# Second network's attention from logits in both layouts, and one token group prepared ahead of the first network's pipeline

## The chip, the cores and the metric

The kernel runs on one core of a Trainium2 chip. The metric is the device time of one execution in microseconds (us). Engines are named as in the profile: PE (TensorE matmuls), PEld (its weight loads), DVE (VectorE), ACT (ScalarE), POOL (GpSimd), SP (SyncE, which issues most of the DMAs here).

## The reference, cut to what matters

```python
# x, ctx: (32, 64, 256).  First network, K = 128, 16 heads, two rounds i = 1, 2 on the same ctx:
h = layer_norm(x)
q, k, v = h @ wq_i + bq_i, ctx @ wk_i + bk_i, ctx @ wv_i + bv_i     # 256 -> 16 * 128
k, v = concat([k, bias_k_i]), concat([v, bias_v_i])                 # 65 keys
x = x + softmax(q k^T / sqrt(128)) v @ wo_i + bo_i
x = x + gelu(layer_norm(x) @ w_fc1 + b_fc1) @ w_fc2 + b_fc2         # after both rounds
# Second network, 16 heads of 16:
q = x @ q_w + q_b                                                   # 64 queries per batch
k, v = split(concat([ctx, x]) @ kv_w + kv_b)                        # 128 keys per batch
attn = where(mask over the 64 ctx keys, q k^T / 16, -inf)
y = softmax(attn) v @ out_w + out_b + x
out = gelu(rmsnorm(y) @ mlp_w1 + b1) @ mlp_w2 + b2 + x
```

## The kernel before, in words

The 2048 tokens are 16 tiles of 128, in G = 4 groups of 512. Products that need precision are three matmuls of rounded high and low parts (`three`, L185 to L187): SRC_HI and SRC_LO hold ctx (half 0) and the normed x (half 1), turned so that features lie on partitions; W, WHI and WLO hold a weight set (a pair of heads: wq, wk, wv, wo), in two buffers.

The first network is one block (from L264). Each engine runs its own program; semaphores are the only order between engines. After a preparation come 64 slots plus 2: slot n handles group n % 4 and pair of heads n // 4 (of 16, eight per round). In a slot PE projects queries and keys (`project`), applies the output projection of slot n - 2, turns a normed group where one is due (`norm_turn`), projects values, forms logits (L404, K = 128 rows by 64 columns), and weighs the values of slot n - 1 (L419, 64 rows by 64 columns). Query projections wait for `norm.lo`, the low part of the normed group, which POOL makes (`norm_lo`, L180). POOL's order in a slot is: normed rows (L129), then in every slot with n % 4 = 2 `split`, which makes the low parts of the next weight set (L313 to L323, and `row`, L306), then `norm_lo`, then the shift of the values (L349). DVE's order in such a slot is: maximum and subtraction of the logits, low part of the context, `round_set` (L631, needs the next weight set in W), the norm's reciprocal and shift (L115, L121), then the rest of the softmax.

The preparation (POOL's `split(0, 0)` and `norm_lo`, PE from L478, ACT `ctx_round`, DVE `ctx_rest`) turns and splits all four ctx groups and norms, turns and splits groups 0, 1 and 2 of x; group 3 is normed at the end of slot 0 and turned in slot 1. ctx groups land in V[0] and V[1], each twice; weight sets 0 and 1 are loaded among them.

The second network's projections are one block (L870 to L983). It begins with POOL memsets (L878 to L882) and three small DVE instructions (L914 to L916) on which PE's first transposes (L945) wait. Its attention is the next block (L1022 to L1164): 64 steps, two per batch of 64 queries. In a step POOL expands the queries of 8 heads with a mask so that each head keeps its own 16 of 128 rows (QE, L1033); PE forms logits with queries on partitions (L1055, four of 128 x 128) and adds the mask (L1059), DVE takes the maximum (L1134) and subtracts it (L1139), ACT takes the exponential (L1123), PE turns the weights (L1069, four transposes), ACT copies them (L1104), PE weighs the values (L1081, 64-column tiles, two heads side by side), DVE divides (L1146, L1151). Every second step PE turns the result (L1090), ACT adds the bias (L1119), DVE and POOL split it (L1156, L1040). An fp32 matmul shows as two records. A batch leaves 59 records of PE: 16 of L1055, 2 of L1059, 8 of L1069, 32 of L1081 and 1 of L1090.

Then come the output projection with the norm, and a multilayer network.

## Time and profile before

| | us |
|---|---|
| median of 3 runs (1383.22 to 1383.46) | 1383.3 |
| the profiled execution | 1383.66 |
| its span, first to last instruction | 1381.7 |
| PE busy | 1311.4 (95%) |
| DVE, ACT, POOL busy | 881.0, 605.8, 603.3 |

The span is what the trace covers; 1.96 us of the execution lie outside it. Times in rows count from the span's start. A slot of the first network takes 13.63 us in the steady stretch. PE's idle time lies in few places, and the view of waits names what ended each.

### The profile page before, as it was taken

The numbers are of one execution on the slowest core, as the hardware profiler recorded it, in microseconds if no ns is written. First come the engines' busy times: TensorE is split into PE (matmuls) and PEld (weight loads), VectorE is DVE, ScalarE is ACT, GpSimd is POOL, SyncE is SP. The second block draws the span as 40 slices with busy tenths as digits, with TensorE's granted clock in tenths as the row PEclk, the third lists the DMA queues.
The fourth block names the chain that finished last, engine by engine and source line by source line (L and its number), as shares of the span: only waits on it lengthen the run. The fifth ranks groups of instructions, "written<-read, shape, count | busy, mean of one in ns | idle before, by whom it ended". The sixth has DMA issues, their size and how long they took to land. (4 is left out here: it accounts for less than half of the span.)

```text
span 1381.7 us, 33156 instructions
## 1 busy us (share of the span) xinstructions
PE 1311.4 (95%) x14427; PEld 1181.0 (85%) x14427; DVE 881.0 (64%) x1764; ACT 605.8 (44%) x1047; POOL 603.3 (44%) x553
## 2 busy tenths in 40 slices
PE   3999999999999999999999999978989999996898
PEld 3889898989899988998989898967887899996787
DVE  6566667676767975676766767775223588886322
ACT  3543434343443763434343434354214266666421
POOL 4524244244144771433424414557550055555654
PEclk8999999999999999999999999999999999999999
DMA  7011011010010110101101101001000000002000
GB/s 246 2 40 40 2 39 40 1 39 14 28 40 2 39 40 1 40 1 40 39 2 39 40 1 39 2 1 28 1 8 1 0 2 2 3 2 65 5 31 31
DMA packets 31764, 35.91 MB, mean 26 GB/s; under 512 B 956, under 2 KB 29188, under 8 KB 31620
## 3 DMA queue, kind: packets, MB, share of 16 engines
q1 hardware_dynamic: 31394, 33.70, 7.6%
q8 instruction: 114, 1.87, 0.5%
q14 instruction: 30, 0.24, 0.1%
q10 hardware_dynamic: 226, 0.10, 0.0%
HBM read 31.70 MB, written 2.10 MB: 24 GB/s over the span
## 5 line engine op out<-in xcount | busy, mean ns | idle before, releaser
L349 POOL TENSOR_TENSOR V<-V,DV 128x512 f32<-128x512 f32 x128 | 163.1, 1280 | 439.7 <-ACT V L528 433.8
L185 PE MATMUL bank<-SRC_HI,WHI 128*128 128x512 f32 x576 | 235.7, 409 | 7.5 <-PEq L265 4.3
L187 PE MATMUL bank<-SRC_HI,WLO 128*128 128x512 f32 x576 | 228.7, 397 | 0.0
L610 DVE STREAM_TRANSPOSE PRT<-PR 32x256 f32<-32x256 f32 x512 | 223.4, 436 | 8.3
L186 PE MATMUL bank<-SRC_LO,WHI 128*128 128x512 f32 x576 | 228.4, 396 | 0.0
L528 ACT ACTIVATE V<-bank 128x512 f32<-128x512 f32 x128 | 76.6, 598 | 252.3 <-PE bank L187 252.2
L566 DVE TENSOR_REDUCE mx<-logits 128x8 f32<-128x520 f32 x64 | 44.7, 699 | 193.0 <-PE logits L404 192.7
L185 PE MATMUL bank<-WHI,CHI 128*128 128x256 f32 x512 | 144.9, 283 | 4.6 <-DVE CLO L590 4.6
L185 PE MATMUL bank<-WHI,SRC_HI 128*128 128x256 f32 x512 | 144.5, 282 | 0.0
L186 PE MATMUL bank<-WLO,CHI 128*128 128x256 f32 x512 | 144.3, 282 | 0.0
L187 PE MATMUL bank<-WHI,CLO 128*128 128x256 f32 x512 | 144.2, 282 | 0.0
L186 PE MATMUL bank<-WLO,SRC_HI 128*128 128x256 f32 x512 | 144.1, 281 | 0.0
L187 PE MATMUL bank<-WHI,SRC_LO 128*128 128x256 f32 x512 | 143.5, 280 | 0.0
L185 PEld LDWEIGHTS bank<-SRC_HI,WHI 128*128 128x128 f32 x576 | 109.7, 190 | 33.6 <-POOL SRC_LO L180 7.9
L187 PEld LDWEIGHTS bank<-SRC_HI,WLO 128*128 128x128 f32 x576 | 109.2, 190 | 25.3
L186 PEld LDWEIGHTS bank<-SRC_LO,WHI 128*128 128x128 f32 x576 | 109.8, 191 | 21.7
L521 ACT ACTIVATE KT<-bank,PB 128x512 f32<-128x512 f32 x128 | 88.0, 688 | 88.0 <-PE bank L187 88.0
L313 POOL TENSOR_TENSOR WLO<-W,WHI 128x512 fp32r<-128x512 f32 x68 | 92.3, 1388 | 61.3 <-DVE WHI L631 61.3
L621 DVE TENSOR_TENSOR X<-X,bank 128x512 f32<-128x512 f32 x128 | 86.1, 686 | 42.9 <-PE bank L187 39.1
L510 ACT ACTIVATE CHI<-bank 128x512 fp32r<-128x512 f32 x128 | 69.6, 596 | 92.0 <-PE bank L419 91.5
L517 ACT ACTIVATE QT<-bank,PB 128x512 f32<-128x512 f32 x128 | 87.5, 687 | 45.9 <-PE bank L187 45.9
L185 PEld LDWEIGHTS bank<-WHI,CHI 128*128 128x128 f32 x512 | 97.2, 190 | 7.6 <-DVE CLO L590 4.9
(169 smaller groups left out, 3069.7 us busy)
## 6 DMA issues: line engine op xcount, KB each, us to landing
W<-in_wall SPq DMA_DIRECT2D x18, 1024.0 KB, 5.4
VROW<-in_vrow SPq DMA_DIRECT2D x18, 256.0 KB, 6.3
V<-in_ctx SPq DMA_DIRECT2D x4, 512.0 KB, 6.0
X<-in_x SPq DMA_DIRECT2D x4, 512.0 KB, 6.9
mlp_w<-in_w SPq DMA_DIRECT2D x2, 1024.0 KB, 7.4
out<-X SPq DMA_DIRECT2D x4, 512.0 KB, 2.9
BO<-in_borow SPq DMA_DIRECT2D x1, 256.0 KB, 6.5
W<-in_qw SPq DMA_DIRECT2D x1, 256.0 KB, 4.2
```

The costliest lines, as they stand in the source:

```text
L185: e.matmul(dst, a_hi, b_hi, start=start, stop=False, **kw)
L186: e.matmul(dst, a_hi, b_lo, start=False, stop=False, **kw)
L187: return e.matmul(dst, a_lo, b_hi, start=False, stop=stop, **kw)
L313: i = e.tensor_tensor(WLO[a][:, j, :, :], W[a][:, j, :, :], WHI[a][:, j, :, :].bitcast(F32), ALU.subtract)
L349: e.tensor_tensor(vs, vs, DV[a][:, :].unsqueeze(1).to_broadcast([P, 2, 2 * K]), ALU.add).then_inc(v_shift, 1)
L510: e.activation(of_batch(CHI, b), by_tile(b), ACT.Copy).then_inc(c_hi, 1)
L517: e.activation(QT[:, h, :], PROJ[h][:, :], ACT.Identity, bias=PB[a][:, 0, h:h + 1]).then_inc(q_out, 1)
L521: e.activation(KT[:, h, :, 0:S], PROJ[2 + h][:, :].rearrange("p (q k) -> p q k", k=S), ACT.Identity, bias=PB[a][:, 1, h:h + 1]).then_inc(k ...
L528: e.activation(V[n % 2][:, 2 * j:2 * j + 2, :], PROJ[j][:, :].rearrange("p (t n) -> p t n", n=256), ACT.Copy).then_inc(v_out, 1)
L566: e.tensor_reduce(mx[:, :].rearrange("p (h t) -> p h t", h=2), logit, AX_X, ALU.max).then_inc(mx_done, 1)
L610: i = e.transpose(PRT[b * S + z:b * S + z + 32, :, y:y + 32], PR[b * S + y:b * S + y + 32, :, z:z + 32])
L621: e.tensor_tensor(xs, xs, bank[3 + j][:, :].rearrange("p (t n) -> p t n", n=256), ALU.add).then_inc(x_settled, 1)
```

## The change: what it does

Start of the first network. x and ctx of group 0 are loaded first, then weight set 0, then the other groups without a wait; ctx groups 2 and 3 land in the buffer W[1], so weight set 1 is loaded only when ctx group 3 has been turned. Only group 0 of ctx and x is prepared ahead. Slot 0 projects keys before queries and turns ctx group 1 and x group 1 in between; ctx groups 2 and 3 are turned ahead of `scores` in slots 0 and 1. Groups 2 and 3 of x are normed at the end of slots 0 and 1 and turned in slots 1 and 2. DVE makes the low parts of wk and wq of set 0, POOL those of wv and wo, with `norm_lo` of group 0 between the two. POOL's order in later slots is unchanged. The rows of v biases are loaded under a semaphore of their own, and not for the last two weight sets.

Second network's projections. The mask is loaded on two rows and once more turned (`maskt`, made into the column bias MB); ONE and MA get a second row; DVE makes NI (the identity times -1) and HM4.

Its attention. One step per batch instead of two. Heads are taken four to a half of the partitions (HM4), so QE has 2 x 4 x 64 elements, made once per batch. `by_row` forms the logits with queries on partitions in 64-row tiles, halves alternating between two banks, only for DVE's maximum (one reduction over 1024 elements). The 128 x 128 block of maxima is transposed (TURN) and copied by ACT (TS). `by_column` forms the logits again with keys on partitions (64-row tiles, 256 wide) and adds minus the maxima with NI as weights; ACT takes the exponential of 1024 elements with the mask as bias and writes the turned weights themselves. The subtraction on DVE, the eight transposes of weights, their copies and the copy of V (L1110) are gone; the values' matmuls stay. PE's order in a step is by_row(s), by_column(s - 2), TURN(s - 1), transpose of the result (s - 5), values (s - 3).

```diff
-        bank = [es.enter_context(nc.psum_tensor(f"bank{i}", [P, 512], F32)) for i in range(5)]
+        bank01 = es.enter_context(nc.psum_tensor("bank01", [P, 2, 512], F32))
+        bank23 = es.enter_context(nc.psum_tensor("bank23", [P, 2, 512], F32))
+        bank4 = es.enter_context(nc.psum_tensor("bank4", [P, 512], F32))
         logits = es.enter_context(nc.psum_tensor("logits", [P, 2, 512], F32))
-        bank += [None, None, es.enter_context(nc.psum_tensor("bank7", [P, 512], F32))]
+        bank7 = es.enter_context(nc.psum_tensor("bank7", [P, 512], F32))
+        bank = [bank01[:, 0, :], bank01[:, 1, :], bank23[:, 0, :], bank23[:, 1, :], bank4, None, None, bank7]
...
-            CB = PROJ[0:2], bank[3:5]
-            cin = V
+            CB = PROJ[0:2], bank[3:5], PROJ[2:], PROJ[2:]
+            NB0 = logits[:, 0, :], logits[:, 1, :]
+            cin = [V[0][:, :, :], V[1][:, :, :]] + [W[1][:, 2 * i:2 * i + 2, :, :].rearrange("p j c n -> p (j c) n")
+                                                    for i in range(2)]
...
+                    load_x(0)
+                    load_ctx(0)
+                    load(0, 0)
+                    load_x(1)
+                    load_ctx(1)
+                    load_ctx(2)
+                    load_x(2)
+                    load_ctx(3)
+                    load_x(3)
+                    e.dma_start(BO[:, :, :].rearrange("p l d -> p (l d)"), borow.partition_broadcast(P)).then_inc(bo_in, 16)
+
+                    e.wait_ge(ctx_turned, G * DC)
                     load(1, 1)
...
+                        if m == 0:
+
+                            e.wait_ge(vec_copied, 1)
+                            e.tensor_copy(PB[a][:, :, :], PH[:, :, 0:2]).then_inc(pb0_set, 1)
+                        for j in range(4) if m else (2, 3):
                             i = e.tensor_tensor(WLO[a][:, j, :, :], W[a][:, j, :, :],
                                                 WHI[a][:, j, :, :].bitcast(F32), ALU.subtract)
-                        e.wait_ge(w_in[a], 16 * (m - a) + 32)
-                        e.tensor_tensor(DV[a][:, :], VROW[a][:, 0, :], VROW[a][:, 1, :], ALU.subtract)
+                            if m == 0 and j == 2:
+                                i.then_inc(w0_v, 1)
+                                norm_lo(e, norm, 0, 0)
...
+
+                                e.wait_ge(ctx_lo, DC)
+                                e.wait_ge(w0_lo, 1)
+                                for h in range(2):
+                                    project(n, 1, 0, k_done, k_out, h)
+                                e.wait_ge(w0_lo, 2)
                             if n % PER < G:
...
+                                turn_ctx(1)
+                            if n == 1:
+                                e.wait_ge(w_split, 1)
+                            if 1 <= n <= 2:
+
+                                e.wait_ge(ctx_lo, (n + 2) * DC)
...
+                            if n <= 1:
+
+                                e.wait_ge(norm.scaled, (n + 2) * DC)
+                                turn_ctx(n + 2)
...
+                    turn_ctx(0)
+                    norm_turn(e, norm, 0, 0, NB0)
...
+                        if n == 0:
+                            norm_rstd(e, norm, 0, 1)
+                            norm_apply(e, norm, 0, 1)
+                            ctx_rest(1)
+                        elif turned(n) is not None:
                             norm_rstd(e, norm, *turned(n))
...
+                            if n <= 1:
+                                e.wait_ge(x_in[n + 2], 16)
+                            else:
                                 e.wait_ge(x_settled, 2 * u + 2)
                             norm_stats(e, norm, *normed(n))
+                        if n <= 1:
+                            ctx_rest(n + 2)
 
...
+                    norm_rstd(e, norm, 0, 0)
+                    norm_apply(e, norm, 0, 0)
...
-                    e.wait_ge(x_in[G - 1], 16)
+                    round_set(0, 0)
+                    e.wait_ge(w_hi, 1)
+                    for j in (1, 0):
+                        e.tensor_tensor(WLO[0][:, j, :, :], W[0][:, j, :, :], WHI[0][:, j, :, :].bitcast(F32),
+                                        ALU.subtract).then_inc(w0_lo, 1)
+                    e.wait_ge(x_in[1], 16)
+                    norm_stats(e, norm, 0, 1)
...
+                        e.memset(MB[:, :], 0.0).then_inc(mbi_set, 1)
+                        for a in range(2):
+                            e.memset(NMX[a][:, :, :], 0.0).then_inc(one_set, 1)
+                        e.wait_ge(v_one, 1)
+                        e.wait_ge(ma_set, 1)
+                        e.wait_ge(mbi_set, 1)
+                        for a in range(2):
+                            e.wait_ge(one_set, 3 + a)
+                            e.memset(ONE[a * S:a * S + 1, :], 1.0).then_inc(one_set, 1)
...
+                        e.tensor_scalar(NI[:, :], ident[:, :], -1.0, None, ALU.mult)
+                        e.wait_ge(hm_set, 1)
+                        e.tensor_tensor(HM4[:, :], HM[:, 0:GH // 2], HM[:, GH // 2:GH], ALU.add)
...
+                ROWS, COLS, TURN, ATTN, ATT = bank01, bank23, bank4, logits[:, 0, :], bank7
+                LT, LC, LP, LN, LA, LR = 1, 2, 3, 4, 5, 6
...
+                                e.tensor_tensor(QE[s % 4][:, :, :, :],
+                                                QL[:, :, (s ^ 1) * S:((s ^ 1) + 1) * S].unsqueeze(2).to_broadcast([P, DC, HQ, S]),
+                                                HM4[:, :].unsqueeze(1).unsqueeze(3).to_broadcast([P, DC, HQ, S]),
...
+                        def by_row(b):
+                            e.wait_ge(qe_set, b + 1)
+                            if b >= 1:
+                                e.wait_ge(mxl_done, b)
+                            for m in range(DC):
+                                for r in range(2):
+                                    for t in range(2):
+                                        i = 2 * m + r
+                                        e.matmul(ROWS[:, t, i * NK:(i + 1) * NK], QE[b % 4][HALF[t], m, 2 * r:2 * r + 2, :],
+                                                 KL[HALF[t], m, b, :], start=(i == 0), stop=False, skip_group_check=True)
+                            for t in range(2):
+                                i = e.matmul(ROWS[:, t, :].rearrange("p (j k) -> p j k", k=NK)[:, :, HALF[b % 2]],
+                                             ONE[HALF[t], :], MA[HALF[t], b, :].unsqueeze(1).to_broadcast([S, 4, S]),
+                                             start=False, stop=True, skip_group_check=True)
+                            i.then_inc(row_done, 1)
+                        def by_column(b):
+                            e.wait_ge(ts_out, b + 1)
+                            if b >= 1:
+                                e.wait_ge(expl_done, b)
+                            for m in range(DC):
+                                for t in range(2):
+                                    e.matmul(COLS[:, t, m * 256:(m + 1) * 256], KL[HALF[t], m, b, :],
+                                             QE[b % 4][HALF[t], m, :, :], start=(m == 0), stop=False, skip_group_check=True)
+                            for j in range(4):
+                                for t in range(2):
+                                    i = e.matmul(COLS[:, t, j * NK:(j + 1) * NK],
+                                                 NI[HALF[t], t * S + j:t * S + j + 1].to_broadcast([S, P]),
+                                                 TS[b % 2][HALF[t], :], start=False, stop=(j == 3), skip_group_check=True)
+                            i.then_inc(col_done, 1)
...
+                        for s in range(B + LR):
+                            if runs(s, 0):
+                                by_row(s)
+                            if runs(s, LC):
+                                by_column(s - LC)
+                            if runs(s, LT):
+                                b = s - LT
+                                e.wait_ge(mxl_done, b + 1)
+                                if b >= 1:
+                                    e.wait_ge(ts_out, b)
+                                e.transpose(TURN[:, 0:P], NMX[b % 2][:, :, :].rearrange("p t j -> p (t j)"),
+                                            ident[:, :]).then_inc(turn_done, 1)
+                            if runs(s, LA):
+                                b = s - LA
+                                e.wait_ge(an_done, b + 1)
+                                if b >= 1:
+                                    e.wait_ge(at_out, 2 * b)
+                                e.transpose(ATT[:, 0:P], AN[b % 2][:, :, :].rearrange("p j d -> p (j d)"),
+                                            ident[:, :]).then_inc(at_done, 1)
+                            if runs(s, LP):
+                                b = s - LP
+                                e.wait_ge(expl_done, b + 1)
+                                if b >= 1:
+                                    e.wait_ge(an_done, b)
+                                for m in range(DC):
+                                    for j in range(4):
+                                        for h in range(2):
+                                            q = (j // 2) * 512 + m * 256 + (2 * (j % 2) + h) * S
+                                            i = e.matmul(ATTN[HALF[h], (4 * m + j) * VW:(4 * m + j + 1) * VW],
+                                                         PT[b % 2][:, q:q + S], VL[:, b, 8 * m + 2 * j + h, :],
+                                                         start=True, stop=True)
...
+                        for s in range(B + LR):
+                            if runs(s, LC):
+                                b = s - LC
+                                e.wait_ge(col_done, b + 1)
+                                if b >= 2:
+                                    e.wait_ge(al_done, b - 1)
+                                e.activation(PT[b % 2], COLS[:, :, :].rearrange("p t n -> p (t n)"), ACT.Exp,
+                                             scale=1.0 / DH, bias=MB[:, b:b + 1]).then_inc(expl_done, 1)
+                            if runs(s, LT):
+                                b = s - LT
+                                e.wait_ge(turn_done, b + 1)
+                                if b >= 2:
+                                    e.wait_ge(col_done, b - 1)
+                                e.activation(TS[b % 2][:, :], TURN[:, 0:P], ACT.Copy).then_inc(ts_out, 1)
...
+                                e.tensor_reduce(NMX[s % 2][:, :, 0:4],
+                                                ROWS[:, :, :].rearrange("p t (j k) -> p t j k", k=NK), AX_X,
+                                                ALU.max).then_inc(mxl_done, 1)
```

## Rows read from the trace of the kernel before

**Rows 1.** Waits of PE: engine, tile and line, what it waited for, us, times, longest.
```profile
PE bank L154 <- DVE XN L145: 11.1, 2, 6.2
...
PE bank L945 <- DVE swap L915: 4.7, 1, 4.7
...
PE bank L185 <- POOL SRC_LO L180: 3.3, 1, 3.3
```
**Rows 2.** Windows: stretch, length, busy of PE, PEld, DVE, ACT, POOL (records), clock, DMA.
```profile
44.73:56.32 11.59, 10.81 (x90) 9.21 (x89) 6.92 (x15) 8.44 (x13) 6.05 (x8) 1.00 0.00 1
...
495.48:509.99 14.51, 14.51 (x177) 13.18 (x177) 10.51 (x20) 10.89 (x17) 12.29 (x13) 1.00 0.00 1
509.99:528.24 18.25, 15.00 (x169) 13.26 (x168) 9.26 (x17) 5.65 (x10) 8.86 (x10) 0.91 0.24 74
528.24:541.87 13.63, 13.63 (x169) 12.31 (x169) 9.14 (x18) 5.52 (x9) 2.55 (x3) 1.00 0.01 1
```
**Rows 3.** Timeline of the start: start us, us, engine, line, operation.
```profile
9.38 0.42 DVE L91 BATCH_NORM_STATS2 st<-X 128x6 f32<-128x256 f32 x1
...
11.42 0.20 ACT L110 ACTIVATE sd<-ms 128x4 f32<-128x4 f32 x1 [1.40 <-DVE ms L98]
...
18.62 4.95 POOL L313 TENSOR_TENSOR WLO<-W,WHI 128x512 fp32r<-128x512 f32 x4 [16.59 <-DVE WHI L631]
...
27.84 2.49 POOL L180 TENSOR_TENSOR SRC_LO<-HT,SRC_HI 128x512 fp32r<-128x512 f32 x2
```
**Rows 4.** DMA issues from 0 to 3 us: count, KB, us to landing.
```profile
W<-in_wall SPq DMA_DIRECT2D x1, 1024.0 KB, 7.5
V<-in_ctx SPq DMA_DIRECT2D x1, 512.0 KB, 4.5
```
**Rows 5.** DMA issues from 26 to 33 us, the queue otherwise empty.
```profile
W<-in_wall SPq DMA_DIRECT2D x1, 1024.0 KB, 5.3
```
**Rows 6.** Timeline of DVE, slot 34.
```profile
499.61 1.22 DVE L631 CAST WHI<-W 128x2048 fp32r<-128x2048 f32 x1
```
**Rows 7.** Timeline of PE, into slot 35.
```profile
515.49 0.80 PE L185 MATMUL bank<-SRC_HI,WHI 128*128 128x512 f32 x1 [3.25 <-POOL SRC_LO L180]
```
**Rows 8.** Windows of the second network's attention: its start, a steady stretch, all.
```profile
1104.70:1108.80 4.10, 4.06 (x21) 3.87 (x22) 3.47 (x5) 0.83 (x2) 4.10 (x4) 0.59 0.00 0
1120.00:1240.00 120.00, 120.00 (x1585) 108.76 (x1584) 96.80 (x240) 82.63 (x187) 66.40 (x81) 1.00 0.01 2
1104.70:1252.70 148.00, 145.68 (x1888) 131.77 (x1888) 117.65 (x290) 99.32 (x225) 78.35 (x95) 0.99 0.01 2
```
**Rows 9.** Timeline of PE in that attention, one step and more.
```profile
1162.40 0.27 PE L1059 MATMUL bank<-MA,ONE 128*128 128x256 bf16 x1
1162.51 0.60 PE L1069 MATMUL bank<-ident,XN 128*128 128x128 f32 x4
1163.04 0.65 PE L1081 MATMUL bank<-VS,HT 128*64 128x17 f32 x16
1163.61 0.33 PE L1090 MATMUL logits<-ident,AN 128*128 128x128 f32 x1
1163.78 1.06 PE L1055 MATMUL bank<-KL,QE 128*128 128x128 f32 x8
1164.67 0.27 PE L1059 MATMUL bank<-MA,ONE 128*128 128x256 bf16 x1
```
**Rows 10.** Timeline of PE, first network: logits, values, next projection.
```profile
301.60 1.15 PE L404 MATMUL logits<-KT,QT 128*64 128x65 f32 x32
302.68 1.16 PE L419 MATMUL bank<-PRT,V 64*64 64x64 f32 x64
303.77 0.50 PE L185 MATMUL bank<-SRC_HI,WHI 128*128 128x512 f32 x1
```
**Rows 11.** Groups by form, second network: busy us, mean ns, idle before.
```profile
L1134 DVE TENSOR_REDUCE ml<-bank 128x4 f32<-128x512 f32 x64 | 44.2, 691 | 21.0 <-PE bank L1059 20.8
L1123 ACT ACTIVATE XN<-XN 128x512 f32<-128x512 f32 x64 | 40.3, 630 | 17.3 <-DVE XN L1139 17.2
```

330 lines of the change are left out of this document (126 added, 204 removed).

## The prediction, made before the change was run

> **What bounds the kernel now.** I read the waits of PE first, because PE is busy for 95% of the span: time can be won only where PE idles or where it has fewer or better packed matmuls. The waits [rows 1] put 11.1 us on normed x at the start, 4.7 us on the three small DVE copies that open the second network's projections, and 3.3 us on POOL's low parts once in the middle. Then the windows: the ordinary slot of the first network is PE alone, 13.63 of 13.63 us, one with a turned group 14.51, and the slot entered late took 18.25 [rows 2]. The second network's attention is PE alone too, 120.00 of 120, while DVE has 96.8 and POOL 66.4 [rows 8]. So what the change takes off DVE, ACT and POOL there is worth nothing by itself; PE's new list of matmuls decides. Last I read timelines for what PE waits on.
>
> **First network: start.** Terms are instants from the span's start.
> Group 0 of x is now the first transfer; before, the first one took 4.5 us from 0.8, so it lands at 5.3, and weight set 0 still at 1.84 + 7.5 = 9.3 [rows 4]. Statistics take 2.04 [rows 3]: 7.4; root, copies, reciprocal and the four normed tiles to 9.6; ctx's low parts to 11.0; `round_set` 1.22 [rows 6]: 12.3. DVE's first WLO (wk) has 512 elements, between 0.69 (as a maximum over as many, [rows 11]) and 2 beside a working POOL, taken 1.4: 13.7, and keys start there. PE is at half rate at first, 12 matmuls until 17.5, queries until 20.3. POOL meanwhile: wv's low part (a fourth of 4.95), norm_lo 2.49, wo's 1.3 from 12.3 give 17.5 [rows 3]; of the 4.3 us that DV, tmp, PB and acc took between the two POOL rows I count 2.7 before `w_split`: 20.2, and only then does `w_split` let DVE go on to the normed tiles of group 1 (contended, about 2.5): 23.0. PE, done with ctx group 1 at 21.4, stalls 1.6; then the turn 0.95, values 2.8, ctx group 2 0.95: scores(0) at 27.7. Before it stood at 44.73 (the first window begins with it, [rows 2]): 17.0 earlier. Ahead of the first projection this is the whole gain, and the steps below give much of it back.
> Slot 1 took 11.59 with one turned group [rows 2]. It now has one turned group and ctx group 3 besides, 0.95: scores(1) at 40.3. Slot 2 was 13.63 and now turns group 3 of x, so it is like slot 33-34, 14.51 [rows 2]: scores(2) at 54.8, before 44.73 + 11.59 + 13.63 = 69.95: 15.1 earlier.
>
> **What is late next: slot 3.** Slot 2 has n % 4 = 2. So group 3's normed rows, `split` of set 1 and `norm_lo` of group 3 now fall in one slot of POOL, in that order, and PE's queries of slot 3 wait for that norm_lo. The trace shows the same coincidence once, in slot 34, where DVE's round_set began at 499.61 [rows 6] and the queries of slot 35 at 515.49, after 3.25 us idle on SRC_LO [rows 7]: 15.9 us from round_set to queries. That slot cost 18.25 - 13.63 = 4.6 us [rows 2], the idle time plus about 1.3 because the granted clock was 0.91 in it.
> In slot 2 the weights come late as well: set 1 is requested only when ctx group 3 is turned, at 40.3, and takes 5.3 [rows 5]: 45.7, where DVE, by its work in such a slot, would be free at about 44.7. Queued behind this wait on DVE are the norm's shift (so POOL's tiles) and the rest of the softmax; the latter is needed only at the slot's end. Queries of slot 3 then at 45.7 + 15.9 = 61.6. PE is free at 54.8 + 2.17 (logits and values, [rows 10]) = 57.0: 4.6 idle. scores(3) at 61.6 + 13.63 - 2.17 + 1.3 = 74.4, before 83.58. From there slots are as before. **Term 1: -9.2 us.** If the stall did not come, it would be -15.1; if the early part slips by some us, it all slips with it, since round_set waits for ctx group 3. Bounds -15.1 and -5.
>
> **Second network's projections.** POOL gets three more memsets ahead of its first wait, of up to 128 elements each, and DVE's copies ended only when POOL was through. The wait is 4.7 [rows 1]. Three at 0 to 0.2 each: **term 2: +0.4**, bounds 0 and 0.6. NI and HM4 stand behind these copies on DVE, while ACT still evicts the first group. The extra DMAs and the second mask row are needed only in the attention, and DVE idles while PE projects.
>
> **Attention, steady.** Before, a batch has 59 records, 1585 in 120 us [rows 8]: 4.47 us. The parts by start to start [rows 9]: a mask 0.11, four transposes 0.53, values 0.57, result's transpose 0.17, QK 0.89 for 8 records, so 0.11 a record. Four transposes alone are 0.44; in this 0.53 about 0.09, in the 0.57 about 0.10, and on the first of the next kind 0.05 to 0.10 more, are the change between 128-column and 64-column tiles; 16 records of values by themselves are 0.47.
> The new matmuls have 64 rows. The trace of before has no 64 x 128 tile. The nearest rows: L404, 128 rows by 64 columns, 32 records in 1.08 us; L419, 64 by 64, 64 records in 1.09 [rows 10]. Twice the records in the same time, so two row halves work side by side at no cost. I take that value: a pair of halves costs what one 128-row record does, 0.11, and 0.22 at 256 columns.
> by_row: 8 pairs, 0.89. Mask pair 0.11. by_column: 4 wide pairs, 0.88. Minus the maxima: 8 pairs, 0.89. Two transposes 0.22. Values: 2 x 0.47 = 0.94. Sum 3.93. Three changes of tile (into 64 rows, into 128, into 64 columns) at 0.10 to 0.20, taken 0.15: 0.45. Together 4.38 against 4.47, x 32 = -2.9 us. Bounds: no cost for a change 3.93 (-17); 0.3 each 4.83 (+12).
> What the PE list hides: DVE's maximum over 1024 elements (twice 0.69, [rows 11]) runs beside by_column, transposes and values, 3.2 us; the exponential (twice 0.63) has the 2.6 us until the next by_column into the same two banks. Neither decides.
> The Trainium skill (TensorEngine Tiling (Array Packing), Key Properties) says that changing the tiling mode drains TensorE. The trace agrees, with the 0.09 to 0.20 above. By that rule one would count changes: four a batch before (two steps), three after, so 0.15 less; if only the 64-column tile were dear, it would be two less.
>
> **Attention, its ends.** In all 148.0 us for 32 x 4.47 = 143.0 [rows 8]: 5.0 are ends, of which the start at clock 0.59 has about 1.7. After: the banks of by_row are single, so the first batches go one after another: by_row(0) 2.1 (half clock) to 1106.9, maximum to 1108.2, by_row(1) to 1109.9, while DVE makes owh and owl (two at the 1.4 taken above) before maximum 1, 1112.2; by_row(2), by_column(0) to 1115.2; by_row(3); the exponential of batch 0 until 1116.4; by_column(1), values(0): 1119.6. That is 14.9 us for 9.5 of work: 5.4 lost, against about 2 before. The end is 3 to 4 us as before, a little longer for whole batches. Idle PE may keep the low clock longer, 0.5. **Term 3: -2.9 + 4.8 = +1.9**, bounds -13 and +17.
>
> **Sum.** -9.2 + 0.4 + 1.9 = -6.9. From the profiled 1383.66: 1376.8; the median of the runs is 0.36 lower: **1376.4 us**. Its own range, 1371 to 1382.
>
> **Rivals.**
> *No stall in slot 3* (chance 0.12). For: PE's wait in slot 35 was one of a kind. Against: POOL's order there is unchanged and the same three steps meet in slot 2. It would be 15.1 instead of 9.2: 1370.5.
> *Changes of tile cost nothing, or 64-row tiles come cheaper* (0.12). For: 64 x 64 tiles went at 0.017 a record. Against: gaps of 0.1 and more at each change in rows 9 and 10. 3.93 a batch: 1376.4 - 14 = 1362.
> *The halves overlap only in part* (0.24). Place: by_row, the maxima and by_column, 2.77 us a batch with the mask. The gain left, 6.9 us, is 0.22 a batch, 8% of these: from 0.12 us a pair instead of 0.11 the kernel is slower than before. For: rows 10 show 64-column weights, not 128; a load of 128 columns shows a rate of its own of some 0.11 here, as long as the pass it hides behind; each of four matmuls in a row accumulates. Against: that L419 loses nothing at all by having twice as many tiles. With 0.13 a pair, 0.50 a batch: +16, 1392. With none, twice 0.11 a pair, by 2.77 a batch: +89, 1465 (0.05 of the 0.24).
> *The attention's banks bind every batch*: if the exponential of 1024 elements took over 2.3 us, each us more would cost 32. Nothing in rows 11 speaks for it (0.03).
> The rest, 0.49, is my forecast.
>
> **How the numbers follow.** About 0.2% (2.8 us) is what a measurement of this kernel tells from no change. Faster by more, below 1380.5: most of the forecast (0.45), the first two rivals (0.24): 0.69. Within: 0.04 of the forecast, 0.06 of partial overlap: 0.10. Slower, above 1386.1: the rest of partial overlap and the banks: 0.21. The range 1364 to 1389 leaves out the full gain of the second rival on one side and an overlap worse than 0.13 on the other.
>
> **What would show it.** The first logits (L404's successor) near 27.7 us and the fourth near 74.4; a wait of PE on SRC_LO of 4 to 5 us at 57; weight set 1 requested at 40.3. In the attention starts of a pair within some ns, pairs 0.11 apart, a batch every 4.38 us, PE still busy without gaps, DVE near 2.0 us a batch; idle PE of some 3 us in its first 15. Wrong would make it: 64-row records one after another; a slot 3 without a wait; a late load of set 1 that holds DVE long enough to delay the values of slot 2.

## The result, and the profile after

The changed kernel takes 1379.6 us (median of 20 runs, 1374.9 to 1385.0); the kernel before, in the same series, 1383.8 (20 runs, 1381.6 to 1389.2). The ratio is 0.997, 95% interval 0.996 to 0.998: 4.2 us gained, where 6.9 were forecast, and inside the forecast's own range. The profiled execution takes 1377.48 us, span 1375.4. Both kernels vary by more than this gain. The variation goes with stretches at the half level of TensorE's clock (1.2 instead of 2.4 GHz): the mean granted clock of the changed kernel's runs is 0.979 to 0.985 in all up to 1380.1 us and 0.971 to 0.977 in all from 1381.4 us up. So the places below are read from traces, and the sums from the runs.

In the changed kernel `three` is L188 to L190, `norm_turn` L157, `norm_lo` L183, `round_set` L686, the first network's logits L430, its weighted values L445. In the attention by_row is L1117, its mask L1120, by_column L1132, minus the maxima L1136, TURN L1151, the turn of the result L1158, values L1169, the maximum L1221, the exponential L1182.

The view of waits of PE, answering [rows 1] (engine, tile and line, what it waited for, us, times, longest):

```profile
PE bank L188 <- POOL SRC_LO L183: 10.4, 3, 5.9
...
PE bank L1025 <- DVE swap L986: 2.9, 1, 2.9
...
PE bank L157 <- DVE XN L148: 2.6, 1, 2.6
PE bank L1117 <- DVE NMX L1221: 2.4, 2, 1.4
```

The 11.1 us on normed x have become 2.6, and the wait for POOL's low parts has grown from 3.3 us, once, to 10.4, three times (1.2 in slot 0, 5.9 in slot 3, 3.3 in slot 35). NMX is new: the attention's by_row waits for DVE's maximum.

Windows, answering [rows 2] (slots 0, 1, 2, 3, 35) and [rows 8] (the attention's first 10.5 us, a steady stretch, all of it); columns as there: length, busy of PE, PEld, DVE, ACT, POOL (records), clock, DMA share, GB/s.

```profile
29.69:42.16 12.47, 11.69 (x97) 10.03 (x96) 10.13 (x28) 9.45 (x16) 6.21 (x7) 1.00 0.00 0
42.16:57.16 15.00, 14.69 (x178) 13.19 (x177) 11.75 (x22) 10.99 (x17) 9.21 (x11) 1.00 0.54 178
57.16:78.24 21.08, 15.15 (x169) 13.37 (x168) 9.05 (x17) 5.66 (x10) 11.09 (x12) 0.84 0.19 63
78.24:91.88 13.64, 13.64 (x169) 12.29 (x168) 9.13 (x18) 5.53 (x9) 2.55 (x3) 1.00 0.01 1
504.99:522.03 17.04, 13.75 (x169) 12.34 (x168) 9.30 (x17) 5.67 (x10) 8.92 (x10) 1.00 0.25 79
1095.66:1106.20 10.54, 8.13 (x63) 6.79 (x65) 4.63 (x5) 1.56 (x2) 2.94 (x3) 0.51 0.01 2
1120.00:1220.00 100.00, 100.00 (x1744) 90.63 (x1740) 42.73 (x92) 38.44 (x93) 33.42 (x46) 1.00 0.01 3
1095.66:1245.93 150.27, 145.00 (x2433) 129.90 (x2433) 61.00 (x130) 55.87 (x129) 45.62 (x64) 0.97 0.01 2
```

scores(0) stands at 29.69 (44.73 before), and slot 0 starts 15.0 us earlier. Windows 1 and 2 are one token group longer than before, as forecast. Window 3, from scores(2) to scores(3), is 7.4 us longer than an ordinary slot (the fourth row), with PE busy for 15.15 of 21.08 at a clock of 0.84. It gives back more than half of the gain: scores(2) is 12.8 us earlier than before, scores(3) 5.3. From there to the last slot 0.9 is won: 1.2 in slot 35 (17.04 against 18.25), where the clock kept its high level this time, less 0.3 lost before slot 34. The first network has gained 6.2 us by the start of its last slot (904.91 against 911.12).

The attention is 2.3 us longer than before (150.27 against 148.00), though its steady stretch is denser. DVE's work there fell from 0.81 of the time to 0.43, ACT's from 0.69 to 0.38: worth nothing by itself, as the first paragraph of the prediction said, because PE stays busy for 100.00 of 100.

The timeline of PE in the attention, one batch, answering [rows 9]:

```profile
1186.26 1.16 PE L1117 MATMUL bank<-KL,QE 64*128 64x128 f32 x16
1187.25 0.28 PE L1120 MATMUL bank<-MA,ONE 64*128 64x256 bf16 x2
1187.36 1.03 PE L1132 MATMUL bank<-QE,KL 64*128 64x256 f32 x8
1188.23 1.06 PE L1136 MATMUL bank<-TS,NI 64*128 64x128 f32 x16
1189.22 0.33 PE L1151 MATMUL bank<-ident,NMX 128*128 128x128 f32 x1
1189.38 0.27 PE L1158 MATMUL bank<-ident,AN 128*128 128x128 f32 x1
1189.58 0.59 PE L1169 MATMUL logits<-VL,XN 128*64 128x17 f32 x14
```

Sixteen 64-row records in 0.99 us from start to start: the starts of the single records in the trace are 7 ns apart within a pair of halves and 112 ns from pair to pair (216 when 256 wide). A batch, first by_row to first by_row, is 4.369 us; 4.38 was forecast.

### The profile page after: what moved, and what is told of

Its sections match the earlier page's. It is cut to its first block and busy times, and to the rows that moved or that the text cites. A ratio compares the mean times of both kernels' runs of the same rounds, so it can differ in the third digit from the quotient of the medians.

```text
span 1375.4 us, 33939 instructions
## 1 busy us (share of the span) xinstructions
PE 1306.9 (95%) x14971; PEld 1174.6 (85%) x14971; DVE 818.7 (60%) x1608; ACT 562.3 (41%) x952; POOL 572.2 (42%) x526
## 5 line engine op out<-in xcount | busy, mean ns | idle before, releaser
L188 PE MATMUL bank<-SRC_HI,WHI 128*128 128x512 f32 x576 | 235.4, 409 | 16.3 <-POOL SRC_LO L183 10.4
L190 PE MATMUL bank<-SRC_HI,WLO 128*128 128x512 f32 x576 | 228.6, 397 | 0.0
L188 PE MATMUL bank<-WHI,CHI 128*128 128x256 f32 x512 | 144.8, 283 | 4.7 <-DVE CLO L637 4.7
L188 PEld LDWEIGHTS bank<-SRC_HI,WHI 128*128 128x128 f32 x576 | 109.2, 190 | 43.0 <-POOL SRC_LO L183 14.0
L188 PE MATMUL bank<-WHI,SRC_HI 128*128 128x256 f32 x512 | 145.4, 284 | 0.0
L190 PE MATMUL bank<-WHI,SRC_LO 128*128 128x256 f32 x512 | 144.3, 282 | 0.0
L190 PE MATMUL bank<-WHI,CLO 128*128 128x256 f32 x512 | 144.3, 282 | 0.0
L190 PEld LDWEIGHTS bank<-SRC_HI,WLO 128*128 128x128 f32 x576 | 109.0, 189 | 25.6
L188 PEld LDWEIGHTS bank<-WHI,CHI 128*128 128x128 f32 x512 | 97.2, 190 | 7.9 <-DVE CLO L637 5.1
```

What stands on the lines that cost most here:

```text
L188: e.matmul(dst, a_hi, b_hi, start=start, stop=False, **kw)
L190: return e.matmul(dst, a_lo, b_hi, start=False, stop=stop, **kw)
```

## Experiments

A run's median is compared with the 1379.6 us of the changed kernel. In traces the instants of scores(0) to scores(3), the end of slot 35 and the attention's stretch (first by_row to the first projection behind it) are compared.

**The two halves of the change, each alone.** One kernel takes the changed first network and the second network of before; the other the first network of before and the changed second network.

```diff
# first alone: from the projections' constants on, the attention of before
-                ROWS, COLS, TURN, ATTN, ATT = bank01, bank23, bank4, logits[:, 0, :], bank7
+                LT, LP, LA, LR = 2, 3, 6, 8
# second alone: the reverse
```

> The changed first network with the second network's projections and attention of before. Theory: the gain of the change comes from the start of the first network alone (logits of the last slot 6.2 us earlier in the trace), and the attention takes 2.3 us more than before. Then this kernel is faster than before by about 6 us (ratio about 0.9955) and faster than the changed kernel by 1 to 2 us. Rival: the attention is what gains and the start gives nothing that lasts: then within 2 us of before.

> The first network of before with the changed projections and attention. Theory: steady batches gain 32 x 0.11 = 3.7 us, the attention's start at half clock loses 6, so its stretch takes 150.3 us against 148.0; the kernel is slower than before by about 2 us (ratio about 1.0015), unless the projections' start gains something. Rival (the attention gains): faster than before by 2 us or more.

Measured: the first network alone 1379.05 us (5 runs), ratio 0.996 (0.995 to 0.998); the second alone 1384.66 (12 runs), ratio 1.001 (0.9995 to 1.002), the kernel before in the same series 1384.74. So no gain but the first network's is seen. The 2 us that the second half was expected to lose are neither shown nor excluded by its runs, as the interval goes from 0.7 us faster to 2.9 slower; the traces show them. The attention is 148.0 to 148.3 us long with the list of before (three traces), and 150.3 to 151.6 with the new one (five traces of kernels that have it unchanged). Within these five the length goes with the half clock: 10 us of it in the two short ones, 15 in the three long ones, and 4.0 to 4.6 in the old attention.

**POOL's order.** What if `norm_lo` doesn't wait behind the whole of `split`? The low parts of the normed group go in behind the third quarter of WLO, ahead of DV, tmp, PB and acc, once in the changed kernel and once in the kernel before.

```diff
-                    def split(m, a):
+                    def split(m, a, lo=None):
...
+                            if lo is not None and j == 2:
+                                norm_lo(e, norm, *lo)
...
-                            split(pair + 1, 1 - a)
-                        if turned(n) is not None:
+                            split(pair + 1, 1 - a, turned(n))
+                        elif turned(n) is not None:
```

> The changed kernel, but where a slot of POOL holds both the split of a weight set and the low part of a normed group (slots 2 and 34), the low part is made after three of the four low parts of weights, not after the whole split. Theory: PE's waits of slot 3 (5.9 us idle, 7.4 us of slot length with the clock after it) and of slot 35 (3.4 us) are made by POOL's order alone and both vanish: about 10.5 us faster than the changed kernel, ratio to before about 0.989. Rival: the late weight set 1 holds the slot anyway, slot 3 keeps 3 us or more and the gain is under 6.

> The kernel before with that same order of POOL. Theory: only slot 34 of it has the coincidence, so slot 35 falls from 18.25 to about 13.7 and the kernel gains 4 to 4.6 us, ratio 0.997. Rival: PE then waits for something else in slot 35 and the gain is under 2 us.

Measured: 1366.0 us in the changed kernel (4 runs, ratio to before 0.986, 0.985 to 0.988), 13.6 us less where 10.5 were expected, and 1379.7 in the kernel before (5 runs, ratio 0.996, 0.995 to 0.997), 5.0 less where 4 to 4.6 were expected. POOL's timeline of slot 2 in the changed kernel (start, us, engine, line, operation):

```profile
50.57 2.61 POOL L132 TENSOR_SCALAR XN<-X,rs,nm 128x256 f32<-128x256 f32 x4 [5.79 <-DVE nm L124]
53.14 5.01 POOL L331 TENSOR_TENSOR WLO<-W,WHI 128x512 fp32r<-128x512 f32 x4
58.11 0.73 POOL L339 TENSOR_TENSOR DV<-VROW 128x256 f32<-128x256 f32 x1
...
60.74 1.60 POOL L320 TENSOR_TENSOR acc<-acc,tmp 128x256 f32<-128x256 f32 x2
62.30 2.98 POOL L183 TENSOR_TENSOR SRC_LO<-HT,SRC_HI 128x512 fp32r<-128x512 f32 x2
```

and PE's, which is through with the values of that slot at 59.4 and has only this to wait for:

```profile
65.33 0.79 PE L188 MATMUL bank<-SRC_HI,WHI 128*128 128x512 f32 x1 [5.93 <-POOL SRC_LO L183]
```

With the new order, POOL's rows and the window of slot 3:

```profile
52.47 3.78 POOL L331 TENSOR_TENSOR WLO<-W,WHI 128x512 fp32r<-128x512 f32 x3
56.21 2.51 POOL L183 TENSOR_TENSOR SRC_LO<-HT,SRC_HI 128x512 fp32r<-128x512 f32 x2
58.69 1.28 POOL L331 TENSOR_TENSOR WLO<-W,WHI 128x512 fp32r<-128x512 f32 x1
...
56.50:70.23 13.73, 13.70 (x169) 12.30 (x169) 9.34 (x17) 5.66 (x10) 10.69 (x12) 1.00 0.30 97
```

The low parts are there at 58.7 instead of 65.3, when PE wants them at 58.8; the slot falls from 21.08 to 13.73 us, slot 35 to 13.63. Slots 3 and 35 were held by POOL's order alone: the weights are late still (`round_set` at 48.28 us, 48.95 in the changed kernel), and PE doesn't wait. In the two traces the last slot is 11.75 us earlier, not 13.6. The changed kernel's trace shows less of the stall than most executions have: in six traces of the other kernels with this start and the old order, slot 35 takes 18.3 to 19.7 us five times and 17.0 once; in the changed kernel's it takes 17.04.

**The weights' load, alone in its queue.** Weight set 1 was requested at 42.27, and `round_set` began at 48.95, 6.7 us later. Here the load behind it is held back until DVE has rounded set 1.

```diff
                             e.wait_ge(w_split, m + a - 1)
+                            if m + a == 2:
+                                e.wait_ge(w_hi, 2)
                             load(m + a, a)
```

> The changed kernel, with SP's load of half set 2 of the first weight matrix (the one behind half set 1) held back until the high parts of half set 1 have been copied, so that set 1 is alone in its queues. In the changed kernel set 1 is asked for at 42.27 us and its round_set on DVE starts at 48.95, 6.7 us later, where 5.3 was forecast; the next load is issued at 43.30. Theory (two loads behind one another share the DMA engines): round_set of set 1 starts about 5.3 us after its request, some 1.3 us earlier, the queries of slot 3 begin about 1.3 us earlier, and the run is 1 to 1.5 us shorter than the changed kernel, if set 2 itself isn't late for its slot. Rival (the 6.7 us are the time of one load at this place, whatever runs beside it): no change in the time to round_set, and a run the same to 0.3 us.

Measured: 1380.0 us (7 runs, ratio to before 0.9965), not to be told from the changed kernel; a gain of 1 to 1.5 us, as expected, would be too small to show in these medians. Rows of the changed kernel (DVE's timeline, the DMA issues of that time), then of this one:

```profile
48.95 1.23 DVE L686 CAST WHI<-W 128x2048 fp32r<-128x2048 f32 x1 [2.57 <-DMA W<-in_wall]
...
W<-in_wall SPq DMA_DIRECT2D x2, 1024.0 KB, 7.9
```

```profile
46.26 1.23 DVE L688 CAST WHI<-W 128x2048 fp32r<-128x2048 f32 x1 [1.79 <-DMA W<-in_wall]
...
W<-in_wall SPq DMA_DIRECT2D x1, 1024.0 KB, 5.9
```

Alone, request to `round_set` is 5.9 us (40.36 to 46.26), and 6.35 in the last kernel below, which has this edit too. With the next load behind it it is 6.7 in the changed kernel's trace, but 5.6 to 7.1 in six traces of other kernels with that order. The load itself lands sooner when alone (5.9 us against a median of 7.9 for the two), but the time to `round_set` doesn't stand out of the spread, so the theory isn't borne out. The trace shows something else. In the changed kernel, in this one and in the next, `round_set` to the queries of slot 3 is 16.38, 16.36 and 16.38 us: whatever comes ahead of `round_set` passes on to these queries one for one.

And scores(0) is at 27.81 here, with the same wait of PE before `norm_turn` (2.66 us) but without the half clock behind it. The stretch from 20 to 29 us, the changed kernel, then this one:

```profile
20.00:29.00 9.00, 6.35 (x43) 6.14 (x41) 6.23 (x19) 5.07 (x9) 5.29 (x6) 0.81 0.01 3
```

```profile
20.00:29.00 9.00, 6.34 (x77) 5.89 (x75) 7.07 (x21) 6.46 (x13) 5.29 (x6) 1.00 0.01 3
```

The clock is at 0.81 there and at 1.00 here. Of the 1.9 us between the two instants of scores(0), 1.5 lie between `norm_turn` and scores(0) (6.26 us against 4.72) and are this clock stretch; 0.3 lie ahead of it. So most of the 2 us by which slot 0 missed the forecast's 27.7 are the clock.

**DVE's first bias copy.** That wait of PE comes from DVE, which stood 5.1 us at L630 for `w_split`, the semaphore behind POOL's `split` (DVE's timeline of the changed kernel):

```profile
20.65 0.68 DVE L630 COPY KT<-PB 128x16 f32<-128x16 f32 x1 [5.11 <-POOL DV L349]
```

Here it waits for the bias alone.

```diff
-                            e.wait_ge(w_split, pair + 1)
+                            if n == 0:
+                                e.wait_ge(pb0_set, 1)
+                            else:
+                                e.wait_ge(w_split, pair + 1)
```

> The changed kernel, with DVE's copy of the first pair's bias (line 630) waiting only for its own input, and no longer for GpSimd's low parts of the weights (w_split). In the changed kernel DVE waits 5.1 us there before 20.65, TensorE has nothing to do for 2.65 us before the norm turn at 23.43, and its granted clock is at the half level from 24.2 to 27.6; scores(0) starts at 29.69 where 27.7 was forecast. Theory (this wait and the half clock behind it are the missing 2 us of slot 0): the wait of 2.65 us is gone, no half clock falls between 24 and 28, scores(0) starts at about 26 to 27.7, and the 2 to 3.5 us pass on to scores(3) and to the run, 1375.5 to 1378 us against 1379.6. Rival (the start is bound by the loads of the inputs and of the weights, and slot 3 by the second half set, asked for at a time that the loads set): scores(0) is earlier, scores(3) is not, and the run stays within 0.5 us of the changed kernel's.

Measured: 1379.65 us (6 runs, 1374.1 to 1381.4), ratio to before 0.9956 (0.994 to 0.997), again not to be told from the changed kernel. PE at the first `norm_turn`, the changed kernel, then this one:

```profile
23.43 1.23 PE L157 MATMUL bank<-ident,XN 128*128 128x128 f32 x8 [2.65 <-DVE XN L148]
...
29.69 1.15 PE L430 MATMUL logits<-KT,QT 128*64 128x65 f32 x32
```

```profile
20.21 1.04 PE L157 MATMUL bank<-ident,XN 128*128 128x128 f32 x8
...
24.96 1.15 PE L430 MATMUL logits<-KT,QT 128*64 128x65 f32 x32
```

The wait and the half clock are gone, scores(0) is 4.7 us earlier, scores(3) 4.3, and the last slot 3.3 in the profiled run of 1374.08 us. In the trace the gain passes through slot 3, as the first theory says and the rival does not. The median is not in the range of the first theory (1375.5 to 1378) but within the rival's 0.5 us of the changed kernel; whether the gain is real for the run as a whole stays open at a size of up to 3 us.

**The order of the halves.** by_row does all of one half, then all of the other.

```diff
-                            for m in range(DC):
-                                for r in range(2):
-                                    for t in range(2):
+                            for t in range(2):
+                                for m in range(DC):
+                                    for r in range(2):
```

> The changed kernel, with by_row's matmuls in another order: all those of the first half of the tokens (64 rows of the array), then all those of the second half, where the changed kernel takes the two halves by turns. In the changed kernel the two matmuls of a pair start 6 to 7 ns apart and a pair takes 112 ns. Theory A (overlap needs the two halves next to each other in the queue): by_row takes 8 x 0.11 us more or so, +0.9 us a batch, +28 us in all for 32 batches, about 1407 us. Theory B (the engine keeps streaming whatever half is next, and only the rate of loading 64 rows counts): within 2 us of the changed kernel. By the rows of a lone 64-row matmul of before the one or the other is open; A has 0.75 of my belief.

Measured: 1398.9 us (4 runs, ratio to before 1.0105). The attention takes 169.1 us instead of 150.3; a batch 4.915 instead of 4.369, 0.546 more where 0.89 was expected. PE's timeline:

```profile
1183.22 1.37 PE L1117 MATMUL bank<-KL,QE 64*128 64x128 f32 x13
1184.33 0.28 PE L1120 MATMUL bank<-MA,ONE 64*128 64x256 bf16 x1
1184.44 0.27 PE L1117 MATMUL bank<-KL,QE 64*128 64x128 f32 x1
1184.45 0.47 PE L1132 MATMUL bank<-QE,KL 64*128 64x256 f32 x1
1184.55 0.38 PE L1117 MATMUL bank<-KL,QE 64*128 64x128 f32 x2
```

The rows merge records; taken singly, the first half's start every 112 ns, and the second half's first starts 554 ns after the first half's, and from there both lists run side by side at 112 ns each. At 1184.45 the first half is already in by_column while the second still does by_row, so the records do not start in the order of the program. Neither theory as written: side by side they do run, without standing next to each other; what is lost is the head start of 0.55 us, which has the size of the 0.546 of the period. The Trainium skill (TensorEngine Tiling (Array Packing), Key Properties) says that different tiles can load weights and multiply in parallel, independently; the trace agrees, with its two lists at 112 ns a record each.

**Two more changes of tile a batch.** TURN (128 rows) goes between by_row and by_column (64 rows).

```diff
-                            if runs(s, LC):
-                                by_column(s - LC)
                             if runs(s, LT):
...
+                            if runs(s, LC):
+                                by_column(s - LC)
                             if runs(s, LA):
```

> The changed kernel, with the turn of the row maxima (128 x 128 tile) put between by_row (64-row tiles) and by_column, where the changed kernel has it behind by_column; the work is the same. The changes of tile shape in the changed kernel cost 61 to 100 ns each in the trace (a first pair of 206 ns instead of 112, a gap of 140 ns, a step of 166 to 202 ns on leaving). Theory (a change of tile shape drains the array and is paid each time): two more changes a batch, about +0.28 us a batch, +9 us in all, about 1388 us; in the trace the steps at the new borders show 0.1 to 0.2 us each. Rival (the steps seen are waits on PSUM or on operands, not the price of the tile): within 1.5 us of the changed kernel, or a change through the waits of the turn alone: the turn then waits for DVE's maxima, which are done earlier or later than its new place.

Measured: 1394.0 us (4 runs, ratio 1.007). The attention takes 160.9 us, 10.7 more; a batch 4.717 us, 0.348 more, with PE busy 100.00 of 100 in the steady stretch and no idle time ahead of TURN in its timeline, so it isn't a wait for DVE or ACT. PE's timeline:

```profile
1184.43 0.28 PE L1120 MATMUL bank<-MA,ONE 64*128 64x256 bf16 x2
1184.64 0.33 PE L1149 MATMUL bank<-ident,NMX 128*128 128x128 f32 x1
1184.90 1.13 PE L1132 MATMUL bank<-QE,KL 64*128 64x256 f32 x8
```

From start to start the mask's pair takes 0.21 instead of 0.11, TURN 0.26 where it took 0.17, by_column 0.97 instead of 0.87. A change of tile is a price paid each time, not a wait: about 0.17 a change here, 0.15 taken in the forecast. That is 11 us of the 14 by medians, where 9 were expected. In the profiled run the rest lies mainly ahead of the attention: 1.3 us before the last slot and 3.8 between it and the attention, of which 1.7 are a longer wait on three DVE copies (term 2 below) and the other 2 go with more half clock (23.9 us against 10.2).

**Row logits in two sets of banks.** The attention's start has two gaps on NMX. Here the banks alternate.

```diff
-                ROWS, COLS, TURN, ATTN, ATT = bank01, bank23, bank4, logits[:, 0, :], bank7
+                ROWS2, COLS, ATTN = (bank01, logits), bank23, bank4
+                TURN, ATT = bank7[:, 0:P], bank7[:, P:2 * P]
...
-                            if b >= 1:
-                                e.wait_ge(mxl_done, b)
+                            ROWS = ROWS2[b % 2]
+                            if b >= 2:
+                                e.wait_ge(mxl_done, b - 1)
```

The transpose of the result comes ahead of TURN in a step and, as it shares TURN's bank, also waits for ACT's copy of the maxima before.

> The changed kernel, with the row logits in two sets of banks by turns; the turn of the maxima and the context's turn share one bank instead, the context's first. Work and arithmetic are the same. In the changed kernel the second and the third by_row wait 1.82 and 1.48 us for DVE's maxima of the batch before, and the clock stays at its half level for 10.2 us of the attention's start (3.4 before the change). Theory (the one set of row banks makes these gaps, and the gaps keep the clock low): both gaps are under 0.5 us, the half clock is shorter, and the run is 2 to 6 us shorter than the changed kernel (1373.6 to 1377.6). Rival (the pipeline fills at the pace of DVE's chain whichever bank is free, and the wait moves on to the turn, the transpose or the values): the gaps reappear at another instruction, and the run is within 1 us. A cost is possible too: the shared bank makes the turn wait for the context's copy, which would show as a period above 4.37 us a batch, each 0.03 us of it being 1 us of the run.

Measured: 1379.6 us (6 runs, 1376.3 to 1380.4, ratio to before 0.996, 0.994 to 0.997). Windows of the attention's first 10.5 us and of all of it:

```profile
1100.98:1111.52 10.54, 10.54 (x123) 9.10 (x123) 6.15 (x6) 2.90 (x5) 3.98 (x5) 0.84 0.01 2
...
1100.98:1246.48 145.50, 142.64 (x2433) 128.15 (x2433) 61.11 (x130) 55.75 (x129) 45.57 (x64) 0.99 0.01 2
```

Both gaps are gone, the start holds 123 records instead of 63 in the same time, the clock there is 0.84 instead of 0.51 and a batch still takes 4.369: 4.8 us off the attention, now 2.5 shorter than before the change. Yet the median is the changed kernel's, outside the 1373.6 to 1377.6 expected. The profiled run shows where the gain went. 1.5 us went ahead of the last slot. 3.8 us went between the first network's last slot and the attention (194.5 us instead of 190.7): 1.7 of them are the wait on the DVE copies, 4.66 us instead of 2.92 with the same instructions (term 2 below), and the other 2.0 go with the half clock, 23.9 us instead of 10.2. Another 2.0 us went behind the attention (half clock 22.3 against 17.1 us). What lies ahead of the attention can't come from its better start, and traces of kernels with the single row banks have as much half clock in both places (24.3 us in front, 21.4 behind, with POOL's new order and with the load alone). So the better start met this clock, and no run shows that it brings any of it about.

**All together.** The new POOL order, the early bias copy, the load alone, the two sets of row banks.

> All that helped or may help, together: GpSimd's low parts of the norm rows put in among its splits instead of behind them (the edit of the run at 1366.0 us), DVE's first bias copy without its wait for GpSimd, the second half set's load alone in its queue, and the row logits in two sets of banks. If the parts add up: 1366.0 less 2 to 3.5 for the bias copy, less 1 for the load, less 2 to 6 for the banks: 1356 to 1361 us. Rival (with the stalls of slots 3 and 35 gone, the first network is bound by the loads of its weights at the start, so the earlier scores(0) is lost again in slots 1 and 2): only the banks count, 1360 to 1364 us. If the banks cost a longer period, 1366 or more.

Measured: 1362.28 us (4 runs, 1360.2 to 1362.5), ratio to before 0.984 (0.982 to 0.985): 22 us faster than the kernel before, 17 than the changed one, 3.7 less than with POOL's order alone. The trace has scores(0) at 25.46 (29.50 with POOL's order alone), the last slot at 889.27 (893.16), and the attention in 145.6 us (151.6). It has slots of

```profile
52.60:66.34 13.74, 13.71 (x169) 12.28 (x168) 9.35 (x17) 5.66 (x10) 10.70 (x12) 1.00 0.30 97
506.39:520.02 13.63, 13.63 (x170) 12.31 (x169) 9.14 (x18) 5.52 (x9) 2.55 (x3) 1.00 0.00 1
```

for slots 3 and 35. The gains that hardly showed alone are there in the places where they were made, 3.9 us at the start and 6.0 in the attention. Against POOL's order alone the median shows 3.7 of these 9.9; that kernel's profiled run was the slowest of its four (1370.3), so its trace flatters the comparison. The median misses the sum of the parts (1356 to 1361) by 1.3 us and lies in the range that the rival gave (1360 to 1364), but not for the rival's reason: scores(0) is 4.0 us earlier and the last slot still 3.9, so the start's gain is not lost in slots 1 and 2. How much of each part lasts in an average run stays open.

## Why the prediction was right, and where it was off

The time (1376.4 forecast, 1379.6 measured), its sign and its range held. Term by term:

*Term 1, the first network: -9.2 forecast, -6.2 in the trace, -5.7 by the medians of the run that has only this half.* The mechanism is the one forecast: a start 15 us earlier (17 forecast), of which the wait for SRC_LO in slot 3 takes back a large part. The size was off at three places, and they add up to the 3.8 us by which scores(3) came late (78.24, not 74.4). First, scores(0) at 29.69 instead of 27.7: 1.5 of these 2 us are a stretch of 3.4 us at the half clock behind a wait of PE. The wait itself was in the forecast (1.6 us, measured 2.65), the clock was not; the run with the load alone, where it stayed high, has 27.8. Second, request of weight set 1 to `round_set`: 5.3 forecast from [rows 5], a load in an empty queue; 6.7 measured. The runs don't show why: it was 5.6 to 7.1 in other traces, and 5.9 and 6.35 with the queue made empty. Third, `round_set` to queries: 15.9 forecast from [rows 6, 7], 16.4 measured, because norm_lo took 2.98 instead of 2.50 us. DVE works beside it in both slots; what made it longer in slot 2 isn't shown. The idle time of slot 3 was 5.9 us instead of 4.6. The bet that a coincidence seen once, in slot 34, would come back in slot 2 was right, and the run with POOL's new order shows it to be the cause in both slots. The rival "no stall in slot 3" is refuted as a forecast, and is what that edit makes of the kernel. One thing flatters this term: slot 35 kept the high clock in the changed kernel's trace and gave 1.2 us that were not in the forecast; most other traces don't have them.

*Term 2, the projections' start: +0.4 forecast, 0 by the code, -1.7 in the trace by chance.* The wait on the copies is 2.9 us in the changed kernel, 4.7 before. But 2.9 and 4.7 occur in kernels whose code here is the same: 2.9 also in the kernel before with POOL's new order, which differs from it in nothing here, and 4.7 in three of the nine traces with the three new memsets. So the forecast's reading of [rows 1], that the copies end only when POOL is through, was wrong: they end with one of POOL's memsets, at the latest the long one of MA, and the new ones stand behind it and cost nothing. The difference of 1.7 us is one of executions. DVE and POOL at that place, the changed kernel:

```profile
1028.07 1.12 DVE L985 COPY swap<-ident 128x64 f32<-128x64 f32 x1 [0.32 <-PEq L737]
...
1028.88 0.26 POOL L943 MEMSET ONE<- 128x128 bf16 x1
1029.08 1.96 POOL L944 MEMSET MA<- 128x2048 bf16 x1
```

and the kernel with two sets of row banks:

```profile
1030.37 2.86 DVE L985 COPY swap<-ident 128x64 f32<-128x64 f32 x1 [0.32 <-PEq L737]
...
1031.17 0.26 POOL L943 MEMSET ONE<- 128x128 bf16 x1
1031.37 1.80 POOL L944 MEMSET MA<- 128x2048 bf16 x1
```

The copy ends with POOL's memset of ONE in the one (1029.19 and 1029.14), with that of MA in the other (1033.23 and 1033.17). The Trainium skill (Advanced Engine Details and Errata, VectorE Performance Modes, Mode Summary) says that a port is shared by GpSimd and VectorE's two-port modes, and that the two block each other; the trace agrees in that a copy of 64 columns takes up to 2.9 us and ends within 0.06 us of a memset; which memset lets it go varies.

*Term 3, the attention: +1.9 forecast, +2.3 measured.* Steady -3.2 (32 times 4.369, against 143.0), forecast -2.9. In detail (us from start to start): by_row 1.00 with its change of tile, mask 0.11, by_column 0.87, maxima 0.99, two transposes 0.37, values 1.04; the three changes cost what was taken. The value read from the 64 x 64 tiles, a pair of halves for the price of one 128-row record, held at 128 columns too, so the rival of partial overlap is refuted, and with it the one of free changes of tile. The ends cost +5.5, forecast +4.8. Of those 4.8 the prediction works out 3.4 for the start and 0.5 for the clock; the remaining 0.9, for an end "a little longer", has no working, so the closeness is in part luck. Measured, PE idles 2.9 us longer in the attention (150.27 less 145.00 us, against 148.00 less 145.68), of which 2.4 are the two gaps on the single row banks. The other 2.5 go with 7 us more of half clock (10.2 instead of 3.4), which the forecast had priced at 0.5. The run with two sets of banks, without the gaps and with 3.4 us of half clock at the start, takes 4.8 of the 5.5 back. DVE's reduce took 1.23 us and the exponential 1.12, under the twice 0.69 and twice 0.63 counted, and neither decides.

*Sum.* The trace's span fell by 6.3 us against the 6.9 forecast, but this agreement is luck. The parts are -6.2 to the start of the last slot (forecast -9.2), -2.9 from there to the attention (193.6 to 190.7, forecast +0.4), +2.3 in the attention (forecast +1.9) and +0.5 behind it. The -2.9 makes up for what term 1 lacks, and the change brings none of it about: 1.7 are the wait on the copies, and the kernel before with POOL's new order has 190.9 there with the code of before. By the medians the change gave 4.2 us, so the forecast was 2.7 too large, and the term that was mis-sized is the first.

## What to carry to other kernels

Preparing less ahead moves the pipeline's start, but it also moves the preparation into slots that have an order of their own: look there for the slot where it meets a periodic job on the same engine, and put the piece that the bottleneck engine waits for in front (here 13.6 us by the medians, three times what the change itself brought). A gain made at a wait of a few us shows in the trace at once and in the run perhaps not, as long as the clock's low stretches fall differently from run to run; remove several before judging any. A trace of one execution can also agree with a forecast through parts that the change doesn't touch: compare such parts first. Halves of the array should alternate in the program (apart they cost 17.5 us over 32 batches), and matmuls of one tile shape should stand together (0.17 us a change, 5.6 over 32 batches).

## Of the hardware, not expected

- Two 64-row tiles keep lists of their own: the second half starts late if it stands late in the program (0.55 us, behind four matmuls of the first, eight records), and then neither waits for the other; one was in by_column while the other was in by_row.
- From the first network's last slot to the attention the same instructions took 190.7 to 195.0 us in nine traces. Two things add up in it: the wait on three small DVE copies, 2.9 or 4.7 us, and 10 to 25 us at the half clock. With the short wait it was 190.7 to 190.9 us at 10 to 14 us of half clock and 192.9 to 193.1 at 24 to 25; with the long wait 194.5 to 195.0 at 24. After the same wait of 2.66 us the clock fell in one trace and stayed high in another.
- A DVE copy of 128 x 64 takes 1.12 or 2.86 us in the traces shown, and ends each time with a POOL memset.
